# Spreading ids over the partitions by one-pass matmuls, and asking for weights ten halves ahead

## The chip, the cores and the metric

The kernel runs on all 8 cores of one Trainium2 chip. The batch of 2048 samples is split into 256 per core; no core speaks to another. The time is in device microseconds (us) of the slowest core. Three runs of the kernel before gave 195.76, 196.86 and 205.35 us, a median of 196.86. One of them was profiled apart from these: it took 196.59 us, of which the slowest core (core 4) shows a span of 195.0 us from its first to its last instruction.

## What is computed

Each sample has 40 ids, one per table, and each id picks a row of 64 numbers. All 780 pairs of rows are combined by a 64 x 64 matrix of weights of their own, the 780 scalars are joined with 16 dense numbers, and three layers give one number per sample:

```python
e = jnp.stack([tbl_0[ids[:, 0]], ..., tbl_39[ids[:, 39]]], axis=1)
p, q = e[:, rowidx], e[:, colidx]                    # all pairs i < j of 40
z = jnp.einsum('bie,fie,bif->bi', p, param, q)       # param is (64, 780, 64)
h = jnp.concatenate([z, dense_ctx], axis=1)
h = jnp.maximum(h @ W_top1 + b_top1, 0.0)            # 796 -> 512
h = jnp.maximum(h @ W_top2 + b_top2, 0.0)            # 512 -> 256
y = h @ W_top3
```

## The kernel before

Two tables form a couple; there are 20 couples, and `pT` holds each one turned, so that 128 partitions are 2 x 64 elements and the columns are the 256 samples. The kernel is written engine by engine, with semaphores between the engines; what stands in a queue runs in that order.

**Four looked-up couples.** Couples 0 to 3 have small tables of 1000 rows. Their rows aren't gathered but picked on TensorE by one-hot matrices. The ids of two tables come as one row of 512 numbers (`looked_ids`), one row for each couple on partitions 0, 32, 64 and 96. VectorE and ScalarE cast two rows each into `ids_as_floats` (L405, L336). Four matmuls (L529) spread each row over 125 partitions: the stationary operand is one row of `ones`, the moving operand the 512 ids, so each output row is a copy of the ids. ScalarE copies the result out of PSUM (`take_spread`, L294). VectorE (three of four, L385) and ScalarE (one of four, L305 and L313) turn it into 32 one-hot matrices of 125 x 512, and TensorE multiplies each with the tables, two matmuls of 64 x 256 for each one-hot (L435). Ahead of the spreading matmuls stand four matmuls of zeros, and behind them two (L522), whose results nobody reads.

**Sixteen gathered couples.** GpSimd issues 64 indirect transfers (L274), four to a couple, each followed by a small addition (L283) that spaces them out. TensorE turns a couple (two transposes, L449), ScalarE copies it to `pT` (L322). The semaphore `turned` counts these couples. The kernel's order puts the turn of a couple one or two halves ahead of the first half that needs it.

**The halves.** The pairs are cut into 50 batches of two halves. A half is four matmuls on TensorE (`bilinear`, L473) into one of three slots of PSUM, then one product on VectorE (L415); the semaphore `T_ready` counts the halves whose matmuls are done. Two batches at a time are then summed by eight matmuls each (`reduce`, L487). Behind the last half follow the three layers (L512, L552, L558).

**The weights.** The weights of two batches are one transfer of 512 KB (L251) into a ring of ten batches, issued by the SP queue, 25 in all. SP runs ahead until a wait stops it. Before the change the loads of batches 0 and 2 have no wait, those of 4, 6 and 8 wait until 1, 3 and 5 couples are turned (L247), and from batch 10 on a load waits until the batches whose place it takes are done, 16 halves ahead of its own first half (L249). The weights of the layers (L255 to L258) stand among the loads from batch 20 on.

Of the kernel before, what the change touches and what calls it, by code (L numbers as in the profile page):

```python
# [4 lines left out]

F32 = mybir.dt.float32
I32 = mybir.dt.int32
ALU = mybir.AluOpType
ACT = mybir.ActivationFunctionType
# [2 lines left out]
P = 128  # L12
# [12 lines left out]
LOOKED_ROWS, SLICE_ROWS, SPREAD_ROWS = 1000, 125, 112  # L25
# [3 lines left out]
T_SLOTS, W_RING, PROD_RING = 3, 10, 4  # L29
BATCHES_PER_LOAD = 2  # L30

SHARED = 4
EAGER_LOADS = 4
TOWER_AT = 20

WARM_UP, STAY_WARM = 4, 2
# [44 lines left out]
def units_of(h):  # L81
    return UNITS[UNITS_PER_HALF * h:UNITS_PER_HALF * (h + 1)]
# [11 lines left out]
def build(B, CTX, table_rows, H1, H2):  # L94
    nc = bass.Bass("TRN2", target_bir_lowering=False)

    def dram(name, shape, dt=F32, kind="ExternalInput"):
        return nc.dram_tensor(name, shape, dt, kind=kind).ap()
# [9 lines left out]

    ids_in = dram("ids", (P, BLOCKS, FIELDS), I32)
    looked_ids_in = dram("looked_ids", (len(LOOKED_COUPLES), 2 * B), I32)  # L110
    ctx_in = dram("ctx_t", (CTX, B))
# [6 lines left out]
    row_of_in = dram("row_of", (SLICE_ROWS, SLICES))  # L118
    out = dram("out_y", (1, B), F32, "ExternalOutput")

    ctx = ExitStack()
    with ctx:
        def sb(name, shape, dt=F32):
            return ctx.enter_context(nc.sbuf_tensor(name, shape, dt))

        def psum(name, shape):
            return ctx.enter_context(nc.psum_tensor(name, shape, F32))

        def sem(name):
            return ctx.enter_context(nc.semaphore(name))  # L130

        idx = sb("idx", [P, BLOCKS, FIELDS], I32)
        consts = sb("consts_sb", [P, P + 62 + 32])
# [5 lines left out]
        ctx_t = sb("ctx_sb", [CTX, B])  # L139

        looked_ids = sb("looked_ids_sb", [P, 2 * B], I32)
        ids_as_floats = sb("ids_as_floats", [P, 2 * B])
        ids_everywhere = sb("ids_everywhere", [P, len(LOOKED_COUPLES), 2 * B])
        looked_tables = sb("looked_tables", [P, len(LOOKED), SLICES, E])
        onehot = sb("onehot", [P, ONEHOTS, 2 * B])
# [6 lines left out]
        w2 = sb("w2_sb", [P, M1, H2])  # L152
        zeros = sb("zeros", [P, B])
        ones = sb("ones", [P, P])
        distance = sb("distance", [P, 2, 2 * B])
        started = sb("started", [P, 1])
        space = sb("space", [P, 2, SPACE])
# [14 lines left out]
        def T_slot(h):  # L172

            return T[:, HALF * (h % T_SLOTS):HALF * (h % T_SLOTS + 1)]
# [13 lines left out]
        spread = [T[:, 0:UNIT], T[:, UNIT:2 * UNIT], z[:, :], turn_bank[:, :]]  # L188
# [4 lines left out]
        looked_ids_loaded = sem("looked_ids_loaded")  # L193
        dve_floats_made = sem("dve_floats_made")
        act_floats_made = sem("act_floats_made")
        ids_spread = sem("ids_spread")
        spread_taken = sem("spread_taken")
        row_of_loaded = sem("row_of_loaded")
# [8 lines left out]
        ones_ready = sem("ones_ready")  # L207
# [3 lines left out]
        turned = sem("turned")  # L211
        p_ready = sem("p_ready")
        w_loaded = [sem(f"w_loaded{i}") for i in range(W_RING // BATCHES_PER_LOAD)]
        T_ready = sem("T_ready")
# [19 lines left out]
        @block.sync  # L234
        def _(sp):
            sp.dma_start(idx[:, :, :], ids_in).then_inc(ids_loaded, 16)
            for n in range(len(LOOKED_COUPLES)):
                for k in (2 * n, 2 * n + 1):
                    table = tables[LOOKED[k]].rearrange("(p t) e -> p (t e)", t=SLICES)
                    for rows in (slice(0, SPREAD_ROWS), slice(SPREAD_ROWS, SLICE_ROWS)):  # L240
                        sp.dma_start(looked_tables[rows, k, :, :].rearrange("p t e -> p (t e)"),
                                     table[rows]).then_inc(tables_loaded[n], 16)
            for b in range(BATCHES):
                n, rest = divmod(b, BATCHES_PER_LOAD)
                if not rest:
                    if EAGER_LOADS <= b < W_RING:
                        sp.wait_ge(turned, b - EAGER_LOADS + 1)  # L247
                    if b >= W_RING:
                        sp.wait_ge(T_ready, 2 * (b - W_RING + BATCHES_PER_LOAD))  # L249
                    at = b % W_RING  # L250
                    sp.dma_start(w[:, at:at + BATCHES_PER_LOAD, :].rearrange("p b c -> p (b c)"),  # L251
                                 param_in[n]).then_inc(w_loaded[at // BATCHES_PER_LOAD], 16)
                k = b - TOWER_AT
                if 0 <= k < W1_BLOCKS:
                    sp.dma_start(w1[:, k, :], w1_in[k]).then_inc(w1_loaded[k], 16)  # L255
                if k == W1_BLOCKS:
                    sp.dma_start(w2[:, :, :], w2_in).then_inc(tower_loaded, 16)
                    sp.dma_start(small[:, :], small_in).then_inc(tower_loaded, 16)  # L258
            sp.wait_ge(y_ready, 1)
            sp.dma_start(out, y_sb[:, :]).then_inc(y_stored, 16)  # L260
            sp.wait_ge(y_stored, 16)
# [111 lines left out]
        @block.vector  # L373
        def _(dve):
            def make_onehots(F):

                n = LOOKED_COUPLES.index(F)
                dve.wait_ge(spread_taken, n + 1)
                for t in range(SLICES):
                    i = SLICES * n + t  # L380
                    if i % SHARED == SHARED - 1:
                        continue
                    if i >= ONEHOTS and i % SHARED == 0:
                        dve.wait_ge(onehot_used, (i - ONEHOTS) // SHARED + 1)
                    dve.tensor_scalar(onehot[0:SLICE_ROWS, i % ONEHOTS, :],  # L385
                                      ids_everywhere[0:SLICE_ROWS, n, :],
                                      row_of[:, t:t + 1], None, ALU.is_equal).then_inc(onehot_made, 1)

            def couples_of(h):


                (a, a1), (c, c1) = [[m for m, _ in tiles] for tiles in units_of(h)]
                if a1 > a:
                    assert (a1, c, c1) == (a + 1, a + 2, a + 3), (h, a, a1, c, c1)
                    return pT[:, a:a + 4, :].rearrange("p (v t) n -> p t v n", t=2)
                assert a == a1 and c == c1 and a <= c, (h, a, c)
                if a == c:
                    return pT[:, a:a + 1, :].unsqueeze(1).broadcast_to([P, 2, 2, B])
                return pT[:, a:c + 1:c - a, :].unsqueeze(1).broadcast_to([P, 2, 2, B])

            dve.memset(ones[:, :], 1.0).then_inc(ones_ready, 1)
            dve.memset(zeros[:, :], 0.0).then_inc(zeros_ready, 1)  # L402
            dve.wait_ge(looked_ids_loaded, 16)
            for n in (0, 2):
                dve.tensor_copy(ids_as_floats[32 * n:32 * n + 1, :], looked_ids[32 * n:32 * n + 1, :]  # L405
                                ).then_inc(dve_floats_made, 1)
            dve.wait_ge(row_of_loaded, 16)
            for F in LOOKED_COUPLES:
                make_onehots(F)
            for h in range(HALVES):  # L410
                b, half = divmod(h, 2)
                dve.wait_ge(T_ready, h + 1)
                if half == 0 and b >= PROD_RING:
                    dve.wait_ge(reduced, b - PROD_RING + 1)
                dve.tensor_tensor(prod[:, b % PROD_RING, half, :, :, :],  # L415
                                  T_slot(h).rearrange("p (t v n) -> p t v n", t=2, v=UNITS_PER_HALF),
                                  couples_of(h), ALU.mult).then_inc(prod_ready, 1)

        @block.tensor
        def _(pe):  # L420
# [98 lines left out]
            def warm_up(times):  # L519

                for _ in range(times):
                    pe.matmul(T_slot(1)[:, 0:B], zeros[:, 0:P], zeros[:, :], start=True, stop=True)  # L522

            warm_up(WARM_UP)
            pe.wait_ge(ones_ready, 1)
            pe.wait_ge(act_floats_made, 2)
            pe.wait_ge(dve_floats_made, 2)
            for n in range(len(LOOKED_COUPLES)):
                pe.matmul(spread[n][0:SLICE_ROWS, :], ones[32 * n:32 * n + 1, 0:SLICE_ROWS],  # L529
                          ids_as_floats[32 * n:32 * n + 1, :], start=True, stop=True).then_inc(ids_spread, 1)  # L530
            warm_up(STAY_WARM)
            for F in TURN_AFTER.get(-1, ()):
# [100 lines left out]
```

## Time and profile before

| | core 4, the slowest |
|---|---|
| profiled execution | 196.59 us |
| span | 195.0 us |
| TensorE matmul busy | 189.2 us, 97% |
| VectorE busy | 131.1 us, 67% |
| GpSimd busy | 94.7 us, 49% |
| L473, 400 matmuls in 800 records | 98.0 us |
| L487, in 384 records | 46.2 us |
| L435, in 128 records | 16.0 us |
| L529, the spreading matmuls, in 8 records | 5.63 to 7.71 us of the span |

A matmul of 32-bit floats stands in the profile as two records, each with a weight load. Records overlap, so their durations don't add up to the span. On this core the column of TensorE's granted clock says 1.00 throughout; where the text speaks of the low level there, it goes by how fast weight loads and matmuls of one shape follow each other. The other cores are read too, because they open differently.

### The profile page before, as it was taken

How to read it: one execution, taken by the hardware profiler on the slowest of the kernel's cores; microseconds unless marked ns; L12 is line 12 of the kernel's file. 1: busy time of each engine (PE TensorE's matmuls, PEld its weight loads, DVE VectorE, ACT ScalarE, POOL GpSimd, SP SyncE). 2: the span in 40 equal slices, each digit the busy share in tenths (PEclk: the TensorE clock that was granted, in tenths of full speed). 3: DMA queues.
4: the chain of work that ended last, by engine and by line, in shares of the span. 5: the costliest groups of instructions: out<-in, count | busy, mean ns of one | idle time of the engine just before them, and what ended most of it. 6: DMA issues, size and time to landing. Idle time of an engine off the chain costs nothing.

```text
span 195.0 us, 3968 instructions; the slowest of 8 cores (191.4 to 195.0 us)
## 1 busy us (share of the span) xinstructions
PE 189.2 (97%) x1474; PEld 116.1 (60%) x1474; DVE 131.1 (67%) x128; ACT 27.6 (14%) x56; POOL 94.7 (49%) x130
## 2 busy tenths in 40 slices
PE   6999999999799999999999999999999999999995
PEld 5356675664465555665556665555765555678682
DVE  2399559767767789777798767798777789760000
ACT  4497510100000000100000000100001000010032
POOL 3789888888888889988888400000000000000000
DMA  5993013315942765673344302233212000000000
GB/s 60 283 296 98 22 36 115 131 18 137 376 155 66 232 232 166 193 207 114 128 129 127 124 16 98 108 108 109 91 46 85 0 0 3 0 3 0 0 0 0
DMA packets 8654, 20.05 MB, mean 103 GB/s; under 512 B 2239, under 2 KB 2384, under 8 KB 8636
## 3 DMA queue, kind: packets, MB, share of 16 engines
q1 hardware_dynamic: 6274, 17.56, 26.9%
q0 software_dynamic: 2048, 2.10, 5.8%
q8 instruction: 12, 0.20, 0.4%
q10 hardware_dynamic: 314, 0.14, 0.3%
q14 instruction: 6, 0.05, 0.1%
HBM read 19.80 MB, written 0.00 MB: 102 GB/s over the span
## 4 chain that ended last, share of the span: by engine, by line
PE 93%; DMA 3%; DVE 1%; issue 1%; ACT 0%; DVEq 0%; ACTq 0%; SPq 0%
PE T L473 47%; PE z L487 22%; PE T L435 8%; PE T L512 6%; DMA w<-param 3%; PE turn L449 3%; PE T L522 3%; PE T L552 2%; PE T L529 1%; PE z L494 1%; DVE prod L415 1%; PE T L558 1%; PE z L499 0%; ACT h L368 0%; ACT y_sb L371 0%
## 5 line engine op out<-in xcount | busy, mean ns | idle before, releaser
L415 DVE TENSOR_TENSOR prod<-T,pT 128x1024 f32<-128x1024 f32 x100 | 116.0, 1218 | 36.9 <-PE T L473 28.2
L473 PE MATMUL T<-pT,w 64*128 64x256 f32 x800 | 98.0, 389 | 1.7 <-DMA w<-param 1.5
L473 PEld LDWEIGHTS T<-pT,w 64*128 64x128 f32 x800 | 74.2, 186 | 30.1 <-issue 24.1
L274 POOL DMA_INDIRECT stage<-tbl,idx x64 | 61.4, 960 | 12.8 <-POOL space L283 9.4
L487 PE MATMUL z<-prod,consts_sb 128*32 128x512 f32 x384 | 46.2, 598 | 0.0
L283 POOL TENSOR_TENSOR space<-space 128x200 f32<-128x200 f32 x61 | 32.8, 538 | 1.1
L487 PEld LDWEIGHTS z<-prod,consts_sb 128*32 128x32 f32 x384 | 10.0, 109 | 22.3 <-issue 22.3
L322 ACT COPY pT<-turn 128x256 f32<-128x256 f32 x16 | 6.0, 372 | 101.6 <-PE turn L449 89.3
L435 PE MATMUL T<-onehot,looked_tables 125*64 125x256 f32 x128 | 16.0, 417 | 0.0
L385 DVE TENSOR_SCALAR onehot<-ids_everywhere,row_of_sb 125x512 f32<-125x512 f32 x24 | 13.6, 640 | 3.4 <-issue 3.4
L435 PEld LDWEIGHTS T<-onehot,looked_tables 125*64 125x64 f32 x128 | 9.8, 152 | 6.4 <-issue 2.4
L512 PE MATMUL T<-zs,w_sb 128*128 128x256 f32 x56 | 12.6, 383 | 0.0
L512 PEld LDWEIGHTS T<-zs,w_sb 128*128 128x128 f32 x56 | 10.5, 190 | 2.1 <-issue 0.7
L330 ACT COPY zs<-z 128x512 f32<-128x512 f32 (+1 forms) x4 | 2.1, 532 | 47.3 <-PE z L487 36.3
L449 PEld LDWEIGHTS turn<-consts_sb,stage 128*128 128x128 f32 x32 | 3.2, 141 | 7.8 <-issue 7.8
L522 PE MATMUL T<-zeros 128*128 128x256 f32 x12 | 5.8, 658 | 1.7 <-DVE zeros L402 1.7
L449 PE MATMUL turn<-consts_sb,stage 128*128 128x128 f32 x32 | 7.0, 301 | 0.0
L522 PEld LDWEIGHTS T<-zeros 128*128 128x128 f32 x12 | 3.7, 328 | 3.9 <-issue 3.2
L305 ACT ACTIVATE distance<-ids_everywhere,row_of_sb 125x512 f32<-125x512 f32 x8 | 5.3, 718 | 0.2
L313 ACT ACTIVATE onehot<-distance,ones 125x512 f32<-125x512 f32 x8 | 5.3, 709 | 0.0
L552 PE MATMUL T<-h,w_sb 128*128 128x256 f32 x16 | 3.7, 384 | 0.0
L552 PEld LDWEIGHTS T<-h,w_sb 128*128 128x128 f32 x16 | 3.0, 190 | 0.6 <-issue 0.2
(31 smaller groups left out, 24.7 us busy)
## 6 DMA issues: line engine op xcount, KB each, us to landing
w<-param SPq DMA_DIRECT2D x25, 512.0 KB
looked_tables<-tbl SPq DMA_DIRECT2D x8, 224.0 KB
w_sb<-w SPq DMA_DIRECT2D x7, 256.0 KB
stage<-tbl,idx POOLq DMA_INDIRECT x64
w_sb<-w SPq DMA_DIRECT2D x1, 512.0 KB
looked_tables<-tbl SPq DMA_DIRECT2D x8, 26.0 KB
consts_sb<-consts ACTq DMA_DIRECT2D x1, 111.0 KB
idx<-ids SPq DMA_DIRECT2D x1, 40.0 KB, 1.8
```

The source lines that it names most:

```text
L274: pool.indirect_dma_start(out=stage[:, n, c, x, :], out_offset=None, in_=tables[f][:, :], in_offset=bass.IndirectOffsetOnAxis(ap=idx[:, c, ...
L283: pool.tensor_tensor(space[:, 1, :], space[:, 0, :], space[:, 0, :], ALU.add).then_inc(spaced, 1)
L322: act.copy(pT[:, F, :], turned_values(F)).then_inc(p_ready, 1)
L385: dve.tensor_scalar(onehot[0:SLICE_ROWS, i % ONEHOTS, :], ids_everywhere[0:SLICE_ROWS, n, :], row_of[:, t:t + 1], None, ALU.is_equal).then ...
L415: dve.tensor_tensor(prod[:, b % PROD_RING, half, :, :, :], T_slot(h).rearrange("p (t v n) -> p t v n", t=2, v=UNITS_PER_HALF), couples_of( ...
L435: mm = pe.matmul(turned_values(F)[E * x:E * (x + 1), :], looked_tables[0:SLICE_ROWS, 2 * n + x, t, :], onehot[0:SLICE_ROWS, i % ONEHOTS, B ...
L449: mm = pe.transpose(turn[:, P * c:P * (c + 1)], stage[:, n, c, :, :].rearrange("p x e -> p (x e)"), ident)
L473: mm = pe.matmul(T_slot(h)[:, UNIT * t + B * v:UNIT * t + B * (v + 1)], w[rows, b % W_RING, cols], pT[rows, couple, :], start=True, stop=True)
L487: mm = pe.matmul(z[32 * v:32 * v + 32, :].rearrange("p (t n) -> p t n", t=2), sel(s), prod[:, b % PROD_RING, half, :, u, :], start=(s == 0 ...
L512: mm = pe.matmul(h1_sums[:, B * m:B * (m + 1)], w1[:, k, P * m:P * (m + 1)], zs[:, g, B * t:B * (t + 1)], start=(k == 0 and B * m % UNIT = ...
L522: pe.matmul(T_slot(1)[:, 0:B], zeros[:, 0:P], zeros[:, :], start=True, stop=True)
L552: mm = pe.matmul(h2_sums[m], w2[:, k, P * m:P * (m + 1)], h1[:, k, :], start=(k == 0), stop=(k == M1 - 1))
```

## The change

The spreading matmuls take operands of another type, `float32r`, which TensorE multiplies in one pass at a reduced precision; whole numbers under 1000 keep their value. For that `ids_as_floats` gets this type, and VectorE makes a copy of `ones` in it, `spreader`, ahead of its casts. TensorE waits for `spreader` instead of `ones`. All other matmuls stay as they are.

The waits of the loads of weights become one rule: from batch 4 on, the load of batches b and b+1 waits until the larger of 2(b - 5) and b - 3 halves are done. From batch 8 on that is ten halves ahead of its own first half, 2b. No load waits for `turned` any more.

```diff
-EAGER_LOADS = 4
+EAGER_LOADS, LOADED_AHEAD = 4, 5
...
-        ids_as_floats = sb("ids_as_floats", [P, 2 * B])
+        ids_as_floats = sb("ids_as_floats", [P, 2 * B], F32R)
...
+        spreader = sb("spreader", [P, P], F32R)
...
-                    if EAGER_LOADS <= b < W_RING:
-                        sp.wait_ge(turned, b - EAGER_LOADS + 1)
-                    if b >= W_RING:
-                        sp.wait_ge(T_ready, 2 * (b - W_RING + BATCHES_PER_LOAD))
+                    assert LOADED_AHEAD + BATCHES_PER_LOAD <= W_RING
+                    if b >= EAGER_LOADS:
+                        sp.wait_ge(T_ready, max(2 * (b - LOADED_AHEAD), b - EAGER_LOADS + 1))
...
             dve.memset(zeros[:, :], 0.0).then_inc(zeros_ready, 1)
+            dve.wait_ge(ones_ready, 1)
+            dve.tensor_copy(spreader[:, :], ones[:, :]).then_inc(spreader_ready, 1)
             dve.wait_ge(looked_ids_loaded, 16)
...
-            pe.wait_ge(ones_ready, 1)
+            pe.wait_ge(spreader_ready, 1)
...
-                pe.matmul(spread[n][0:SLICE_ROWS, :], ones[32 * n:32 * n + 1, 0:SLICE_ROWS],
+                pe.matmul(spread[n][0:SLICE_ROWS, :], spreader[32 * n:32 * n + 1, 0:SLICE_ROWS],
```

On SP, behind the loads of the tables, the kernel before has these loads of weights (L251) and of the layers' weights (`w_sb`, L255):

```order
L251 DMA w<-param 128x1024 x2
L251 DMA w<-param 128x1024 [waits turned] x3
L251 DMA w<-param 128x1024 [waits T_ready] x6
L255 DMA w_sb<-w 128x512 x2
L251 DMA w<-param 128x1024 [waits T_ready]
```

The changed kernel has at that place (its L255 is the load of weights, its L259 that of the layers):

```order
L255 DMA w<-param 128x1024 x2
L255 DMA w<-param 128x1024 [waits T_ready] x9
L259 DMA w_sb<-w 128x512 x2
L255 DMA w<-param 128x1024 [waits T_ready]
```

No transfer has moved in the queue; three of them wait for another semaphore, and all from the third on for another count.

VectorE opens before the change with two fills, the two casts of ids and the first one-hot:

```order
L401 MEMSET ones 128x128
L402 MEMSET zeros 128x256
L405 CAST ids_as_floats<-looked_ids_sb 1x512 [waits looked_ids_loaded]
L405 CAST ids_as_floats<-looked_ids_sb 1x512
L385 TENSOR_SCALAR onehot<-ids_everywhere,row_of_sb 125x512 [waits row_of_loaded,spread_taken]
```

and in the changed kernel:

```order
L405 MEMSET ones 128x128
L406 MEMSET zeros 128x256
L408 CAST spreader<-ones 128x128 [waits ones_ready]
L411 CAST ids_as_floats<-looked_ids_sb 1x512 [waits looked_ids_loaded]
L411 CAST ids_as_floats<-looked_ids_sb 1x512
L389 TENSOR_SCALAR onehot<-ids_everywhere,row_of_sb 125x512 [waits row_of_loaded,spread_taken]
```

The copy to `spreader` stands behind the two fills and ahead of the casts; the rest of VectorE's queue is as it was.

## Rows read from the trace of the kernel before

**Rows 1.** Span and mean granted clock by core, cores 0, 4 and 5

```profile
core 0: 194.5 us, clock 0.991
...
core 4: 195.0 us, clock 1.000
core 5: 191.4 us, clock 0.991
```

**Rows 2.** Page, core 4: engines of the chain that ended last, shares of span

```profile
PE 93%; DMA 3%; DVE 1%; issue 1%; ACT 0%; DVEq 0%; ACTq 0%; SPq 0%
```

**Rows 3.** That chain in order of time (start, us, what): its longest DMA

```profile
43.68 6.08 DMA w<-param
```

**Rows 4.** Timeline of core 4: start, us, engine, line, xcount [idle before <-releaser]

```profile
3.96 1.07 DVE L405 CAST ids_as_floats<-looked_ids_sb 1x512 f32<-1x512 int32 x2 [2.36 <-DMA looked_ids_sb<-looked_ids]
...
5.63 1.22 PE L529 MATMUL T<-ids_as_floats,ones 1*125 1x512 f32 x2
...
7.64 2.07 PE L522 MATMUL T<-zeros 128*128 128x256 f32 x4
...
9.64 15.98 PE L435 MATMUL T<-onehot,looked_tables 125*64 125x256 f32 x128
...
13.11 0.24 PEld L435 LDWEIGHTS T<-onehot,looked_tables 125*64 125x64 f32 x2 [0.19 <-issue]
13.54 11.63 PEld L435 LDWEIGHTS T<-onehot,looked_tables 125*64 125x64 f32 x108 [0.19 <-issue]
25.56 1.60 PEld L473 LDWEIGHTS T<-pT,w 64*128 64x128 f32 x16 [0.39 <-issue]
...
50.00 1.13 PE L473 MATMUL T<-pT,w 64*128 64x256 f32 x8 [1.55 <-DMA w<-param]
```

**Rows 5.** Lines L529 and L522 on core 4: ns min/median/max, first and last start

```profile
L529 PE MATMUL T<-ids_as_floats,ones x4: 1052/1119/1210, 5.6 to 6.6; 1*125 1x512 f32 x4
...
L522 PE MATMUL T<-zeros x12: 634/634/794, 1.7 to 9.1; 128*128 128x256 f32 x12
```

**Rows 6.** Timeline of core 1: L435, and from when on its loads close up

```profile
9.52 14.73 PE L435 MATMUL T<-onehot,looked_tables 125*64 125x256 f32 x128
...
10.85 12.94 PEld L435 LDWEIGHTS T<-onehot,looked_tables 125*64 125x64 f32 x120 [0.19 <-issue]
```

**Rows 7.** Timeline of core 0: spreading, first half, the turn that waits

```profile
5.79 0.70 PE L529 MATMUL T<-ids_as_floats,ones 1*125 1x512 f32 x2 [0.29 <-ACT ids_as_floats L336]
...
22.41 1.60 PEld L473 LDWEIGHTS T<-pT,w 64*128 64x128 f32 x16 [0.39 <-issue]
...
48.92 0.41 PE L449 MATMUL turn<-consts_sb,stage 128*128 128x128 f32 x2 [2.74 <-DMA stage<-tbl,idx]
```

**Rows 8.** Stretches of core 0: PE, PEld, DVE, ACT, POOL busy, PEclk, DMA share, GB/s

```profile
50.00:52.00 2.00, 2.00 (x13) 0.53 (x14) 1.03 (x1) 0.00 (x0) 1.75 (x3) 0.50 0.33 30
52.00:54.00 2.00, 2.00 (x14) 0.39 (x8) 0.19 (x1) 0.00 (x0) 1.73 (x3) 0.70 0.13 31
```

**Rows 9.** Timeline of core 5: first half

```profile
23.68 1.60 PEld L473 LDWEIGHTS T<-pT,w 64*128 64x128 f32 x16 [0.39 <-issue]
```

**Rows 10.** Timeline of SP's queue, core 0: three loads of weights at once

```profile
40.54 1.28 SPq L251 DMA_DIRECT2D w<-param  x3
```

**Rows 11.** Issue to landing on core 0: first the loads (L251), then the gathers (L274)

```profile
DMA to landing us min/median/max: 3.1/3.7/7.3
...
DMA to landing us min/median/max: 2.3/3.0/6.7
```

**Rows 12.** Timeline of GpSimd, core 0: last gather of the sixth and of the eighth couple

```profile
42.10 0.96 POOL L274 DMA_INDIRECT stage<-tbl,idx  x1 [0.16 <-POOL space L283]
...
55.42 0.96 POOL L274 DMA_INDIRECT stage<-tbl,idx  x1 [0.16 <-POOL space L283]
```

**Rows 13.** Timeline of core 4: turns of the sixth and the eighth gathered couple

```profile
51.06 0.44 PE L449 MATMUL turn<-consts_sb,stage 128*128 128x128 f32 x2
...
63.22 0.44 PE L449 MATMUL turn<-consts_sb,stage 128*128 128x128 f32 x2
```

More of the change, by code:

```diff
@@ L6 @@
 F32 = mybir.dt.float32
+F32R = mybir.dt.float32r
 I32 = mybir.dt.int32
@@ L195, in build @@
         act_floats_made = sem("act_floats_made")
+        spreader_ready = sem("spreader_ready")
         ids_spread = sem("ids_spread")
```

## The prediction

> **What bounds the kernel now.** I read the spans of all cores first, then the chain that ended last, the opening of several cores in the timeline, and then what each core waits for. TensorE is the bound: it holds 93% of core 4's chain [rows 2]. So the end moves only by what TensorE waits for, or does more slowly, and such places lie in the first 50 us.
>
> From the first half on, every core needs the same time once its waits are taken off. Core 5 starts its halves at 23.68 [rows 9] and spans 191.4 [rows 1]: 167.7 us. Core 4 starts at 25.56 and spans 195.0, 169.4 us, of which 1.55 is one wait for weights at 50.00 [rows 1, 4]: 167.9. Core 0 starts at 22.41 and spans 194.5, 172.1 us; 2.74 of it is a wait for a gather [rows 7], and behind that wait its granted clock is 0.50 for 2 us and 0.70 for 2 more [rows 8], about 2 x 0.5 + 2 x 0.3 = 1.6 us: 167.8. So the span of a core is **the start of its halves + 167.8 + its waits**. The cores that start late wait for weights, those that start early wait for a gather, and both ends come out near 195.
>
> The late cores are late because TensorE opens at its low level, 1.2 GHz. On core 4 two weight loads of L435 take 0.43 us up to 13.54, and from there 108 take 11.63, which is four in 0.43 [rows 4]. Its one-hot matmuls start at 9.64, so they run 3.9 us at half speed and lose 1.95 us. Core 1 has the same opening, but its loads close up at 10.85, 1.33 us after its start at 9.52 [rows 6], a loss of 0.67. Core 0 spreads at the high level, in records of 0.70 us against 1.22 [rows 4, 7].
>
> **Change 1, the spreading matmuls.** On core 4 they run from 5.63 until the zeros start at 7.64 [rows 4], 2.01 us; the four lie on four partition groups and run side by side, so this is the time of one matmul, in two records. Behind them stand two matmuls of zeros and then L435, which begins as soon as these end. At this level a record of 256 columns takes 634 ns and one of 512 takes 1052 [rows 5]: 418 ns for 256 columns, 1.63 ns a column, which is two cycles at 1.2 GHz. Two records stream 2 x 512 x 1.63 = 1.67 us. One pass needs at least one cycle a column, 0.42 us, and saves **1.25 us**. The trace shows no matmul of this type, so I bound it: at most those 1.25; if what remains is a record as today, 512 x 1.63 = 0.83; nothing, if it runs as before. I take 1.25, since one cycle is what the change's name says, and half a record is nearer to it than two. At the high level the same is worth 0.63.
>
> The zeros, ScalarE's copy out of PSUM and the first one-hots move ahead by as much; in order they stay. VectorE's copy to `spreader` costs nothing: ahead of its first cast VectorE sits idle 2.36 us for the ids [rows 4], and the copy stands in that gap. It would need the whole gap to delay a cast. TensorE's wait for it is over long before the wait for the casts, at 5.63, ends.
>
> **Change 1, the clock behind it.** A shorter piece of spreading changes what TensorE has done when L435 starts, and so perhaps when the clock rises. Bounds: nothing lost any more (gain 1.95), or still low until 13.54 with a start 1.25 us earlier (a further loss of 0.6). The two cores seen at this opening lose 1.95 and 0.67. I take the middle, 1.3, for the slowest core of the changed kernel, a gain of **0.65 us**: the spreading, which uses one row of the array in each group, becomes short, and the fuller work on both sides of it moves together.
>
> **Change 2, the loads.** On core 4 the load for batch 8 is asked for at 43.68, when the fifth couple is turned, and takes 6.08 us [rows 3], because those for 10 and 12, whose counts are long reached, are issued with it, as on core 0 [rows 10]. TensorE waits 1.55 us for it [rows 4]. Under the new rule it is asked for when six halves are done, ten ahead of its use, and the others follow four halves apart. Between the turns at 51.06 and 63.22 [rows 13] lie eight halves, 1.52 us each, so ten halves are 15.2 us, against a load's median of 3.7 us and longest of 7.3 [rows 11]. The wait goes: **1.55 us**. From batch 10 on the lead shrinks from 16 halves (24 us) to ten, which costs nothing as long as a load lands within 15 us. Behind a waiting load on SP stand only later loads and the layers' weights; these come six halves, 9 us, later, and are needed behind the last half only.
>
> Next in line is the gather, on early cores. Two things move there: the collision with three loads goes, and the halves start earlier. Core 0 issues the last gather of its eighth couple at 55.42 [rows 12]; at the median of 3.0 us [rows 11] it lands at 58.4. The turn is due 63.22 - 1.55 - 25.56 = 36.1 us after the start of the halves [rows 4, 13]; with a start at 22.41 - 0.63 = 21.8 that is 57.9. A wait of 0.5 us then stands there, and core 0 would end at 21.8 + 167.8 + 0.5 = 190.1, not last.
>
> **The sum.** Core 4: 195.0 - 1.25 - 0.65 - 1.55 = 191.55. The profiled execution has 196.59 for a span of 195.0, 1.6 more, so **193.1 us**. That execution lies 0.3 under the median of 196.86; against the median the change is -1.9%, at the edge of the 2% that a measurement can tell from no change here.
>
> **A rule against it.** With three loads in flight core 0's gather took 6.7 us where the fastest took 2.3 [rows 11]. By that row a gather waits behind loads, and spreading them out frees it. The Trainium skill (DMA: Bandwidth & Descriptors, Queues, rings and completion order) says that each DMA engine goes round between the queues it has work for, packet by packet. By that rule a gather would pass loads in another queue, and its lateness would have another cause, which stays. No other term hangs on it; it is rival D.
>
> **The rivals.**
> - **B, the clock no longer matters.** Core 4's 1.95 us go whole: 193.1 - 1.3 = **191.8 us**. For it: core 0 was at the high level already while spreading. Against it: core 4 ran zeros from 1.7 [rows 5] and was still low at 13.
> - **C, the clock rises later.** Still at 13.54: L435 runs low from 8.39 on, 5.15 us, and loses 2.6 instead of 1.95. Then 193.1 + 1.3 = **194.4 us**. The Trainium skill (TensorE: Matmul & The Clock Gate, Part 1) says that the low level is the default and activity releases it, and the change takes activity out. For it speaks that core 4's clock did not rise in 8 us of weak and broken work.
> - **D, gathers stay as late.** The sixth couple's, issued at 42.10 on core 0, lands 6.7 us later, at 48.8. The turn is due 51.06 - 1.55 - 25.56 = 23.95 us after the start [rows 13], at 45.75. The wait is 3.0 us, and the low clock behind it costs 1.6 again: 21.8 + 167.8 + 4.6 + 1.6 = **195.8 us**.
> - **E, the opening doesn't shorten.** The spreads run as before, or the first one-hot waits for something else; only the 1.55 goes: **195.0 us**.
> - **F, slower: the loads come late.** With ten halves of lead a load that takes over 15.2 us stalls TensorE. 21 loads have this lead; to be 2% slower (200.8 us) they would each have to stall it by 7.7 / 21 = 0.37 us, so land 15.6 us after issue. Against it: the longest took 7.3, and the new rule spreads them.
>
> **Chances.** The forecast 0.60, with its own range 192.2 to 194.0 (the spread at 0.83 instead of 1.25, the clock's loss 0.67 instead of 1.3 or a little more); B 0.15, C 0.10, D 0.07, E 0.05, F 0.03. Faster by over 2% is under 192.9: B and some 0.25 of the forecast's 0.60, **0.40**. Slower by over 2% is F, **0.03**. Within 2%: **0.57**. For 8 in 10 the range takes in most of B and C: **191.3 to 194.9**.
>
> **What the profile will show.** Change 1: one record for each spreading matmul, of 0.6 us or so at the low level, the zeros behind them at about 6.4 on a core like core 4, and L435 at 8.4. The clock: from which time on four weight loads of L435 follow in 0.43 us, near 11 on the latest core. Change 2: single loads on SP, six us apart, no wait of L473 for weights on any core, and gathers at 2.3 to 4 us. Every core's span should be its start of halves + 167.8 + what it still waits. The prediction is wrong if a core still waits for a gather over 2 us, if the first L435 starts later than 8.6 on the late cores, or if the halves alone take another time than 167.8.

## The result, and the profile after

The changed kernel takes **193.64 us** (median, 193.22 to 194.47) against 196.40 for the kernel before beside it; the ratio is 0.986, 95% interval 0.982 to 0.991, a gain that is clear of the noise and under 2%. Medians and ratios, here and below, leave out executions in a slower state, in which the cores of one die show a lower clock than the others (among the four of the kernel before that is the one of 205.35 us). A second set of five rounds, further down, gave 193.49 and 0.987 (0.985 to 0.990). The forecast was 193.1, in a range of 191.3 to 194.9. The profiled execution has 193.47 for a span of 191.9.

The page of the changed kernel, its first lines and the chain that ended last, answers to [rows 2] (L479 is what L473 was, L493 the reduction, L278 the gather, L287 the spacer between two gathers):

```profile
span 191.9 us, 3962 instructions; the slowest of 8 cores (190.7 to 191.9 us)
## 1 busy us (share of the span) xinstructions
PE 185.3 (97%) x1470; PEld 115.9 (60%) x1470; DVE 130.8 (68%) x129; ACT 27.2 (14%) x56; POOL 94.9 (49%) x130
...
PE 67%; POOL 24%; DMA 4%; issue 3%; ACT 0%; POOLq 0%; ACTq 0%
```

Before, TensorE held 93% of the chain. Now the chain of the slowest core runs back from a turn through one transfer (4%) into GpSimd's row of gathers (24%). The bound in the first 60 us has changed hands on this core, though narrowly: TensorE's wait for that transfer is 1.14 us.

What each core does, worked out from its timeline (L479's first weight load, the waits of L455 for a gather) and its span:

| core | start of halves | waits for gathers (which couple) | span | span - start - waits |
|---|---|---|---|---|
| 0 | 21.82 | 1.62 (sixth) | 190.8 | 167.4 |
| 1 | 23.96 | none | 191.3 | 167.3 |
| 2 | 21.72 | 1.76 (sixth) | 190.8 | 167.3 |
| 3 | 23.38 | 1.14 (eighth) | 191.9 | 167.4 |
| 4 | 23.08 | 0.79 (eighth) | 191.2 | 167.3 |
| 5 | 21.75 | 1.19 (sixth), 1.45 (eighth) | 191.8 | 167.4 |
| 6 | 23.49 | none | 190.7 | 167.2 |
| 7 | 24.00 | none | 191.3 | 167.3 |

No core waits for weights any more. The latest start fell from 25.56 [rows 4] to 24.00. The two longest spans are not those of the cores that open last (1 and 7), but of cores 3 and 5, which opened 0.6 and 2.2 us earlier and gave more than that back to gathers.

The opening of core 4, which was the slowest before: TensorE's matmuls, then its weight loads (start, duration, engine, line), against [rows 4]:

```profile
5.63 0.79 PE L535 MATMUL T<-ids_as_floats,spreader 1*125 1x512 f32 x2
...
6.36 2.08 PE L528 MATMUL T<-zeros 128*128 128x256 f32 x4
8.37 5.93 PE L441 MATMUL T<-onehot,looked_tables 125*64 125x256 f32 x46
```

```profile
9.28 0.24 PEld L441 LDWEIGHTS T<-onehot,looked_tables 125*64 125x64 f32 x2 [0.19 <-issue]
9.71 12.99 PEld L441 LDWEIGHTS T<-onehot,looked_tables 125*64 125x64 f32 x120 [0.19 <-issue]
23.08 1.08 PEld L479 LDWEIGHTS T<-pT,w 64*128 64x128 f32 x10 [0.39 <-issue]
```

The spreading is one record where there were two, the zeros follow at 6.36 instead of 7.64, the one-hots at 8.37 instead of 9.64, and the weight loads close up at 9.71 instead of 13.54. Core 7, the last to open, gets its ids later (VectorE casts them at 4.90, on core 4 at 3.63):

```profile
6.39 0.79 PE L535 MATMUL T<-ids_as_floats,spreader 1*125 1x512 f32 x2 [0.89 <-ACT ids_as_floats L340]
...
9.12 1.12 PE L441 MATMUL T<-onehot,looked_tables 125*64 125x256 f32 x4
```

And what cores wait for now: on core 3 the load is issued at 54.75 by SP, the eighth couple's last gather 0.32 us behind it, and the turn waits until 60.45 (GpSimd, SP and TensorE in the timeline):

```profile
54.75 0.33 SPq L255 DMA_DIRECT2D w<-param  x1
55.07 0.95 POOL L278 DMA_INDIRECT stage<-tbl,idx  x1 [0.16 <-POOL space L287]
...
60.45 0.41 PE L455 MATMUL turn<-consts_sb,stage 128*128 128x128 f32 x2 [1.14 <-DMA stage<-tbl,idx]
```

The gather took 5.25 us. On core 6 the sixth couple's last gather is issued 1.02 us ahead of a load; it landed in 2.82 us, and nothing waits:

```profile
41.67 0.96 POOL L278 DMA_INDIRECT stage<-tbl,idx  x1 [0.16 <-PE turn L455]
42.69 0.33 SPq L255 DMA_DIRECT2D w<-param  x1
```

Over the sixth and eighth couples of all cores: nine last gathers with a load issued up to 1.2 us ahead of them landed in 3.5 to 5.3 us (median 4.4), four with a load 0.8 us or more behind them in 2.4 to 3.1. The three left have a load 0.1 to 0.7 us behind them and landed in 3.7 to 4.0, so it seems that a load need not be issued first to slow a gather.

### The profile page after: what moved, and what is told of

It reads as the page before. It is cut to its first block, busy times and chain, and to the rows that moved or that the text cites. A ratio compares the mean times of both kernels' runs of the same rounds, so it can differ in the third digit from the quotient of the medians.

```text
span 191.9 us, 3962 instructions; the slowest of 8 cores (190.7 to 191.9 us)
## 1 busy us (share of the span) xinstructions
PE 185.3 (97%) x1470; PEld 115.9 (60%) x1470; DVE 130.8 (68%) x129; ACT 27.2 (14%) x56; POOL 94.9 (49%) x130
## 4 chain that ended last, share of the span: by engine, by line
PE 67%; POOL 24%; DMA 4%; issue 3%; ACT 0%; POOLq 0%; ACTq 0%
PE T L479 37%; PE z L493 18%; POOL stage L278 16%; POOL space L287 8%; PE T L518 7%; DMA stage<-tbl,idx 3%; PE turn L455 2%; PE T L558 2%; PE z L500 1%; DMA idx<-ids 1%; PE T L564 1%; PE z L505 0%; ACT h L372 0%; POOLq L286 0%; ACT y_sb L375 0%
## 5 line engine op out<-in xcount | busy, mean ns | idle before, releaser
L479 PE MATMUL T<-pT,w 64*128 64x256 f32 x800 | 97.5, 388 | 0.0
L479 PEld LDWEIGHTS T<-pT,w 64*128 64x128 f32 x800 | 74.2, 186 | 27.9 <-issue 21.8
L278 POOL DMA_INDIRECT stage<-tbl,idx x64 | 61.8, 965 | 12.9 <-POOL space L287 9.2
L493 PE MATMUL z<-prod,consts_sb 128*32 128x512 f32 x384 | 46.2, 598 | 0.0
L287 POOL TENSOR_TENSOR space<-space 128x200 f32<-128x200 f32 x61 | 32.7, 536 | 1.1
L493 PEld LDWEIGHTS z<-prod,consts_sb 128*32 128x32 f32 x384 | 10.0, 109 | 22.3 <-issue 22.3
L441 PE MATMUL T<-onehot,looked_tables 125*64 125x256 f32 x128 | 15.0, 382 | 1.4 <-ACT onehot L317 0.7
L441 PEld LDWEIGHTS T<-onehot,looked_tables 125*64 125x64 f32 x128 | 10.4, 136 | 5.9 <-issue 3.6
L455 PEld LDWEIGHTS turn<-consts_sb,stage 128*128 128x128 f32 x32 | 3.2, 140 | 9.0 <-issue 9.0
L455 PE MATMUL turn<-consts_sb,stage 128*128 128x128 f32 x32 | 7.0, 300 | 1.1 <-DMA stage<-tbl,idx 1.1
L528 PE MATMUL T<-zeros 128*128 128x256 f32 x12 | 4.9, 569 | 1.7 <-DVE zeros L406 1.7
L528 PEld LDWEIGHTS T<-zeros 128*128 128x128 f32 x12 | 3.2, 283 | 2.5 <-issue 1.9
```

The lines of the kernel that those rows point to most:

```text
L278: pool.indirect_dma_start(out=stage[:, n, c, x, :], out_offset=None, in_=tables[f][:, :], in_offset=bass.IndirectOffsetOnAxis(ap=idx[:, c, ...
L287: pool.tensor_tensor(space[:, 1, :], space[:, 0, :], space[:, 0, :], ALU.add).then_inc(spaced, 1)
L441: mm = pe.matmul(turned_values(F)[E * x:E * (x + 1), :], looked_tables[0:SLICE_ROWS, 2 * n + x, t, :], onehot[0:SLICE_ROWS, i % ONEHOTS, B ...
L455: mm = pe.transpose(turn[:, P * c:P * (c + 1)], stage[:, n, c, :, :].rearrange("p x e -> p (x e)"), ident)
L479: mm = pe.matmul(T_slot(h)[:, UNIT * t + B * v:UNIT * t + B * (v + 1)], w[rows, b % W_RING, cols], pT[rows, couple, :], start=True, stop=True)
L493: mm = pe.matmul(z[32 * v:32 * v + 32, :].rearrange("p (t n) -> p t n", t=2), sel(s), prod[:, b % PROD_RING, half, :, u, :], start=(s == 0 ...
```

## Experiments

**Each part alone.** e1 keeps the one-pass spreading and puts the old waits of the loads back; e2 keeps the new waits and spreads in two passes as before.

```
e1, load of weights:
-                    if b >= EAGER_LOADS:
-                        sp.wait_ge(T_ready, max(2 * (b - LOADED_AHEAD), b - EAGER_LOADS + 1))
+                    if EAGER_LOADS <= b < W_RING:
+                        sp.wait_ge(turned, b - EAGER_LOADS + 1)
+                    if b >= W_RING:
+                        sp.wait_ge(T_ready, 2 * (b - W_RING + BATCHES_PER_LOAD))
e2, spreading (ids in F32, no spreader):
-                pe.matmul(spread[n][0:SLICE_ROWS, :], spreader[32 * n:32 * n + 1, 0:SLICE_ROWS],
+                pe.matmul(spread[n][0:SLICE_ROWS, :], ones[32 * n:32 * n + 1, 0:SLICE_ROWS],
```

> The changed kernel with the waits of the loads as they were before (one-pass spreading alone). Theory: the halves start as in the changed kernel, at 21.7 to 24.0 us, but three loads again stand at once when the fifth couple is turned. Cores that start near 21.8 then wait 3 us or more for the sixth couple's gather and run at the low clock behind it (1.6 us), cores that start near 24 wait up to 1.5 us for weights; the slowest span comes to 193.5 to 195, 195 to 196.5 us in all, little under before. Rival (each part brings its own share): 196.6 less 1.9 us of the earlier start, 194.7 us.

> The kernel before with the new waits of the loads alone; the spreading is as before. Theory: the halves start as before, at 22.3 to 25.6 us, no core waits for weights, and the slowest core, a late one, ends near 25.6 + 167.8 = 193.4, 195.0 us in all; a saving of 1.5. Rival (the loads are the whole of it): the time of the changed kernel, 193.6 us. Second rival (a load that is asked for later costs something of its own): a wait of L473 for weights shows again.

e1: 196.6 us, ratio 1.002 (0.998 to 1.007). e2: 194.8 us, ratio 0.993 (0.989 to 0.997). In e1 the halves start at 21.7 to 23.7, as early as in the changed kernel, and the time is not measurably better: the turn of core 2 waits 2.49 us for its sixth couple, and core 3 for gather and weights (TensorE's turns on core 2; waits of core 3: total, times, longest):

```profile
48.08 0.41 PE L455 MATMUL turn<-consts_sb,stage 128*128 128x128 f32 x2 [2.49 <-DMA stage<-tbl,idx]
```

```profile
PE turn L455 <- DMA stage<-tbl,idx: 1.5, 1, 1.5
PE T L479 <- DMA w<-param: 0.5, 1, 0.5
```

That profiled execution, 194.83 us, is the fastest of e1. In the five others counted, 196.3 to 197.0, the slowest core shows a mean granted clock of 0.99, which is what 3.4 us at 1.2 GHz make of a span of 195; where in the span they lie is not on record. In the kernel before, cores 0 and 6 fell to 0.50 for 3.4 us behind their gather waits.

In e2 no core waits for weights and no gather wait sums to more than 1.1 us, but the low cores open as late as before; core 2 starts its halves at 25.43 and ends last, at 193.1:

```profile
9.65 15.85 PE L435 MATMUL T<-onehot,looked_tables 125*64 125x256 f32 x128
25.43 0.92 PE L473 MATMUL T<-pT,w 64*128 64x256 f32 x6
```

So neither part carries the gain: nothing measurable and 0.7% alone, 1.4% together. The time is the largest over eight cores, of which some are held by the opening and some by transfers. Either part alone shortens one kind of core and leaves the other.

**Where the loads stand among the gathers.** e3 asks for loads eight halves ahead instead of ten, e12 six; e11 is e3 again in five rounds, e10 the changed kernel itself in five rounds, as a measure for e9, e11 and e12.

```
-EAGER_LOADS, LOADED_AHEAD = 4, 5
+EAGER_LOADS, LOADED_AHEAD = 4, 4     (e3, e11; e12: 4, 3)
```

> The changed kernel with LOADED_AHEAD 4 instead of 5: loads are asked for 8 halves (12.2 us) ahead and 3 us later against the gathers. Theory (a gather lands late because a load was issued just ahead of it): on cores that start near 21.8 the sixth couple's last gather, 4.4 to 5.3 us in the changed kernel with its load 0.7 to 1.2 us ahead, lands in 2.4 to 3.2, and its wait of 1.2 to 1.8 us goes; these cores end near 189.5. The slowest is then a core that starts near 24.0: 191.4 span, 193.0 us. Rival (gathers are late by themselves, and queues pass each other): waits of 1 to 2 us for the sixth or eighth couple stay as they are. Second rival: eight halves are too few for a load and L473 waits for weights.

> The changed kernel itself, on the chip and beside the runs of the version with eight halves of lead and 160 elements. Theory: as at first, 193.2 to 194.5, median 193.6, ratio 0.985 to the kernel before; slowest either an early core with 1 to 2.6 us of gather waits or the core that opens last. Rival: on another chip gathers land sooner or the clock rises at other times, and the medians of the two versions are apart by less than 0.3 us or in the other order.

> The changed kernel with loads asked for eight halves ahead instead of ten, and the spacer as it was: the version that left the early cores 0.8 to 1.2 us of gather waits where the changed kernel leaves 1.1 to 2.6. Theory: where an early core with gather waits is the slowest, this version is faster by 0.5 to 1; where the slowest is the core that opens last, it is equal. Median 193.2, ratio to the kernel before 0.984. Rival: the slowest is nearly always the core that opens last, median 193.5 or more, no difference from the changed kernel (193.49 and 193.64 in its two sets).

> The changed kernel with loads asked for six halves ahead, 9.1 us at 1.52 a half. Loads landed in 3.0 to 9.0 us so far, so nearly all are there in time. Theory: the lateness of a gather comes from a load that is issued just ahead of it; three microseconds more between them leave the sixth couple's last gather (41.7 to 42.4) ahead of its load, so it lands in about 3 us and the early cores wait 0 to 0.6 there; no new wait of the halves for weights over 0.5; median 193.0 to 193.5. Rival: with 9.1 us of lead the first load that takes 8 to 9 us stalls the halves on some cores, 0.5 to 1.5 us each time, and the time is 194 or more.

e3: 193.42 us, ratio 0.982 (0.976 to 0.989). e10: 193.49, 0.987 (0.985 to 0.990). **e11: 192.54, 0.980 (0.978 to 0.983)**. e12: 193.51, 0.986 (0.983 to 0.990). The intervals of e10 and e11 don't touch: eight halves are better than ten, by 0.5% in the times and 0.7% in the ratios (the kernel before, measured beside each, was itself 0.3% apart). e11 and e12 stood beside the same runs of the kernel before, and there eight halves beat six by 0.5%. In e3 cores 0 to 3 open at 21.5 to 21.9 and wait 0.8 to 1.2 us in sum, where the changed kernel's cores with such starts (0, 2 and 5) wait 1.6 to 2.6; here core 0 for its sixth and eighth couple:

```profile
45.81 0.41 PE L455 MATMUL turn<-consts_sb,stage 128*128 128x128 f32 x2 [0.40 <-DMA stage<-tbl,idx]
...
58.73 0.41 PE L455 MATMUL turn<-consts_sb,stage 128*128 128x128 f32 x2 [0.73 <-DMA stage<-tbl,idx]
```

In e3 and e11 the slowest profiled core is the one that opens last (25.05 and 24.89), without any wait. In e11 one core waits at all, core 5, for 0.6 us; as no core of that execution opened ahead of 22.9, this alone says little, and the landings below say more. With six halves the waits are back, on core 4 twice:

```profile
46.51 0.41 PE L455 MATMUL turn<-consts_sb,stage 128*128 128x128 f32 x2 [0.93 <-DMA stage<-tbl,idx]
...
60.12 0.41 PE L455 MATMUL turn<-consts_sb,stage 128*128 128x128 f32 x2 [1.41 <-DMA stage<-tbl,idx]
```

That fells the theory written for e12, that three us more of distance free the gather, and shows what it had overlooked: loads are issued every four halves, so ten and six halves of lead put them on the same halves, and eight halves in the middle between. The last gathers of the sixth and eighth couple landed in a median of 4.0 and 4.1 us with ten halves (first and second trace), 3.9 with six, 2.8 and 2.7 with eight. Of these three leads, then, it is the place of the load among the gathers that counts, not the length of the lead. What exactly holds the gather is not settled: in e11 loads issued 1.05 to 2.6 us ahead of a gather left it at 2.3 to 3.3 us (one 3.4 us ahead at 4.0), where in the changed kernel three at 1.1 and 1.2 left it at 4.1 to 4.7.

**The spacing of the gathers.** e6 shortens the spacer, e7 does so with eight halves of lead and one matmul of zeros, e9 a little with eight halves.

```
-SPACE = 200
+SPACE = 96      (e6, e7; e9: 160)
```

> The changed kernel with the spacer between two gathers cut from 200 to 96 elements. Theory: the early cores wait for the sixth and eighth couple because eight gathers are issued 1.667 us apart, 13.3 us for a couple, against 12.2 us for eight halves. The spacer's sum takes 0.53 us now; at between half of that and no less, the distance is 1.40 to 1.67, and at 1.40 the sixth couple's last gather (the 24th) comes 5 us earlier. All waits for gathers go, each core spans its start of halves + 167.3, 189.0 to 191.3, and the time is near 192.7, set by the core that opens last. Rival: gathers that come closer together collide with the loads of weights and with the tables in the opening: they land as late, or the halves start 0.5 us or more later, and the time is 193.5 or more.

> The changed kernel with loads asked for eight halves ahead, one matmul of zeros behind the spreading and 96 elements in the spacer. Theory: no waits at all behind the start of the halves, and the low cores start 0.3 to 0.6 us earlier: latest start 23.6, span 190.9, time 192.4 (191.9 to 192.9), ratio 0.978. Rival: the latest start is that of a core whose ids land late or whose clock rises late, near 25, as on core 7 with loads eight halves ahead (25.05): 193.5 to 194, ratio 0.984, no better than the changed kernel.

> The changed kernel with loads asked for eight halves ahead and 160 elements in the spacer. From the two spacers seen (536 ns for 200 elements, 361 ns for 96) one of 160 takes 469 ns, so gathers come 1.60 us apart, and the last gather of the sixth couple is issued 1.4 us earlier, that of the eighth 1.9 us. Theory: with eight halves of lead alone the early cores still waited 0.4 to 0.8 us for those two couples; here no core waits for a gather, every core spans its start of halves + 167.3, and the slowest is the one whose halves start last: between 23.5 and 25.0 as in the kernels with one-pass spreading so far, so 192.4 to 194, median near 193.0, ratio to the kernel before 0.983 and to the changed kernel 0.997. Rival: a shorter spacer brings the die-wide stalls that 96 elements brought on cores 0 to 3 (204 to 223 us), 200 us or more.

(Four gathers make a couple, so the eight at 1.667 us in the text for e6 are two couples.) e6 took 225.42 us, e7 225.46 (medians of all executions), e9 204.14 (ratio 1.044, 1.036 to 1.051): cores 0 to 3 stalled, in all nine executions of e6 and e7, and core 3 in all six of e9, in one of them core 2 too. Cores 4 to 7 of the profiled executions did what the theory says. The spans and mean granted clock of e6:

```profile
core 0: 204.7 us, clock 0.992
...
core 3: 222.8 us, clock 0.946
core 4: 189.2 us, clock 1.000
core 5: 189.1 us, clock 1.000
core 6: 190.5 us, clock 1.000
core 7: 188.8 us, clock 1.000
```

On cores 4 to 7 of e6 and e9 no turn waits for a gather, and every span is the start of the halves + 167.3 (188.8 on core 7, which started at 21.49). In e6 the last gather of the sixth couple is issued at 37.8 to 38.5 there, some 3.7 us earlier, and landed in 2.4 to 2.5 us. So the early cores' waits hang on GpSimd's pace: four gathers 1.667 us apart are 6.67 us, four halves 6.08. But that pace could not be raised here: on core 3 of e9 the chain has four us that come from nothing its own trace shows, where ScalarE and VectorE stand and GpSimd goes on with its gathers:

```profile
23.11 4.28 another core or an unknown queue
```

Why cores 0 to 3 stall, and only they, is open. With 200 elements no kernel here stalls as long, but short stops of that look are there: on core 0 of e11 VectorE and ScalarE stand from 13.6 to 15.5 us while GpSimd goes on, the end of VectorE's wait comes from nothing the trace shows, and this core, whose weight loads closed up at 10.1, opened at 24.89 and was the slowest of that execution.

**The clock.** e5 leaves one matmul of zeros behind the spreading instead of two, e8 runs the four spreading matmuls three times over.

```
e5:
-WARM_UP, STAY_WARM = 4, 2
+WARM_UP, STAY_WARM = 4, 1
e8:
+            for again in range(3):
                 for n in range(len(LOOKED_COUPLES)):
                     mm = pe.matmul(spread[n][0:SLICE_ROWS, :], ...)
+                    if again == 2:
+                        mm.then_inc(ids_spread, 1)
```

> The changed kernel with one matmul of zeros behind the spreading instead of two. Theory: on cores at the low level the first one-hot matmul waited for the two zeros (core 4 of the changed kernel: zeros 6.36 to 8.44, one-hots from 8.37); with one it starts when the first one-hot is made, 1.38 us behind the end of the spread as on core 0 (6.13 to 7.51), so near 7.8; the halves of these cores start 0.3 to 0.6 us earlier; cores at the high level, which wait 0.3 us for the one-hot already, don't move; gather waits stay (1 to 2.6 us in sum on the early cores). The time is then 193.2, within 0.5 of the changed kernel's. Rival: with less work ahead of the one-hots the clock rises later, so that the weight loads of the one-hots close up later than 11.3 on the low cores or a high core falls back; starts near 24.5 or later, 194 or more.

> The changed kernel with its four spreading matmuls run three times in a row (each starts its sum anew), so that the spreading lasts 1.5 us at the high and 2.4 us at the low level, as the two passes of the kernel before did (1.4 and 2.4). Theory: it is the length of the weak work, not the type of the numbers, that decides what the clock does behind it: as before, several of the cores that spread at the high level fall back to 1.2 GHz at 8 to 9 us, and the loads of the one-hots close up only near 11 to 13.5 on the low cores; starts up to 25, time 194.5 or more by the opening. Rival: the clock follows something else (the type, or chance): no core falls back, the low cores rise between 9.7 and 11.3 as in the changed kernel, and starts are later only by the 1.0 us (high) and 1.6 us (low) that the repeats take, those behind the zeros included.

e5: 194.59 us in its one execution. On low cores the one-hots do start half a microsecond earlier, at 7.86 on core 4, held by VectorE's one-hot; but the weight loads close up at 13.01, where they did at 9.71:

```profile
6.36 1.22 PE L528 MATMUL T<-zeros 128*128 128x256 f32 x2
7.86 6.46 PE L441 MATMUL T<-onehot,looked_tables 125*64 125x256 f32 x34 [0.28 <-DVE onehot L389]
```

```profile
13.01 1.08 PEld L441 LDWEIGHTS T<-onehot,looked_tables 125*64 125x64 f32 x10 [0.15 <-issue]
```

Core 0, which spread at 2.4 GHz, fell back: granted clock 0.50 from 8.5 to 11.8 (stretch, busy time of PE, PEld, DVE, ACT, POOL, then the clock).

```profile
8.50:11.80 3.30, 3.30 (x20) 2.36 (x18) 3.30 (x7) 3.30 (x7) 2.94 (x5) 0.50 1.06 268
```

The halves start at 23.4 and 24.4 on cores 0 and 4, against 21.8 and 23.1 in the changed kernel; in e7, with one matmul of zeros too, cores 5 and 7 start them at 25.7 and 25.1. Of the eight cores of e5 and e7 that were at 1.2 GHz behind the zeros, three stayed there for 5.1 to 6.0 us of one-hots, the others for 1.7 to 3.0. With one pass and two zeros (changed kernel, e1, e3, e9 to e12) 30 cores were, and stayed for 1.3 to 3.0, one (core 7 of e3) for 4.3. That speaks for the rival. That the second matmul of zeros pays for itself is not shown: other cores of e5 opened early, the mean start of its eight is 22.9 as in the changed kernel, and it ran once. The slowest core of e5 was another, core 6, whose eighth couple came 1.94 us late and which ran the next 3.3 us at 0.51.

e8: 194.34 us in its one execution. The three repeats show what one matmul costs, on core 3 at 1.2 GHz:

```profile
5.49 0.79 PE L536 MATMUL T<-ids_as_floats,spreader 1*125 1x512 f32 x2
...
6.05 0.66 PE L536 MATMUL T<-ids_as_floats,spreader 1*125 1x512 f32 x2
...
6.48 0.66 PE L536 MATMUL T<-ids_as_floats,spreader 1*125 1x512 f32 x2
...
7.07 2.07 PE L528 MATMUL T<-zeros 128*128 128x256 f32 x4
```

The second and third start 0.43 us apart, for 512 columns 0.84 ns each, which is one cycle at 1.2 GHz. Three are therefore 1.6 us in all, not the 2.4 that the expectation wanted to reach (nor did the two passes before last 2.4: from 5.63 to 7.64 is 2.0 [rows 4]). No core fell back and the two low cores rose at 10.4 and 10.8, so the theory (the length of the weak work alone decides) got no support, but the length lies between that of the two kernels (0.7 and 2.0), and the question stays open. The latest start of e8, 25.44 on core 3, is no sign of the clock either: VectorE stood there for 1.01 us until 16.0, as on core 0 of e11. What the traces show without it: with the old spreading (before, e2 and e4) 13 of 24 cores left the spreading at 2.4 GHz, and 5 of them fell to 1.2; with one pass and two zeros 26 of 56 did, and 1 fell. On core 5 the same stretch before and after:

```profile
8.50:11.50 3.00, 3.00 (x18) 2.11 (x16) 3.00 (x6) 3.00 (x7) 2.65 (x5) 0.50 1.03 260
```

```profile
8.50:11.50 3.00, 3.00 (x31) 2.40 (x29) 2.62 (x6) 3.00 (x7) 2.79 (x4) 1.00 0.98 256
```

**A constant that moved.** Before, the two cores without waits (3 and 5) needed 167.7 us behind the start of their halves; the changed kernel's cores need 167.2 to 167.4. e4 is the kernel before with only VectorE's wait and copy, into a tile that nobody reads.

```
+            dve.wait_ge(ones_ready, 1)
+            dve.tensor_copy(spare[:, :], ones[:, :])
```

> The kernel before with nothing but one more wait and a 128x128 copy on VectorE behind its two fills (the copy goes to a tile that nobody reads). From the first half to the end the cores of before take 167.8 us, those of the changed kernel 167.4. In the trace of before every core has a product on VectorE near 111 to 115 us that starts 0.42 us late. Theory: that delay hangs on the place of the instruction in VectorE's queue, and two more instructions ahead move it to where it is hidden; start to end is 167.4 without waits here. Rival: the 0.4 comes with the loads or the gathers; start to end stays at 167.8 and the late product stays at its place.

196.03 us, and the cores of e4 without waits need 167.2 to 167.3. Core 4's products on VectorE near 111 to 116 us, before and in e4, and TensorE behind them before:

```profile
115.22 3.49 DVE L415 TENSOR_TENSOR prod<-T,pT 128x1024 f32<-128x1024 f32 x3 [1.73 <-PE T L473]
```

```profile
111.75 4.62 DVE L418 TENSOR_TENSOR prod<-T,pT 128x1024 f32<-128x1024 f32 x4 [1.36 <-PE T L476]
```

```profile
116.59 1.13 PE L473 MATMUL T<-pT,w 64*128 64x256 f32 x8 [0.20 <-DVE prod L415]
```

Before, one product begins 0.4 us late (1.73 instead of 1.36 of idle time), the same one on each core; with two more instructions ahead in VectorE's program it is on time. e2, which has the new waits of the loads and not the two instructions, keeps the delay on all eight cores, and e1, which has the old waits and the instructions, has it on none. That the two instructions do it is shown; why is not.

## Why the forecast came out, and which of its steps did not

The time lay 0.5 us above the forecast, inside its own range of 192.2 to 194.0. Step by step:

- **Change 1, the matmuls.** Right. Core 4's zeros start 1.28 us earlier (7.64 to 6.36); the forecast had 1.25. At 2.4 GHz, core 0's start 0.79 earlier (6.86 to 6.07), of which 0.16 is an earlier start of the spreading (5.79 to 5.63): 0.63, as said. One cycle a column is what e8 measured. VectorE's copy (0.16 us at 1.52) was hidden.
- **Change 1, the clock.** The direction was right and the size too small. Cores 4, 6, 1 and 7 run low for 1.3 to 2.2 us of one-hots, which costs half of it, 0.7 to 1.1, where the step took 1.3. What it did not see: three cores of before (2, 3 and 5) had fallen back behind the spreading, and no longer do, so the early cores gained up to 2.2 us of start (core 2: 23.90 to 21.72; core 5: 23.68 [rows 9] to 21.75) where the step gave them 0.63. The Trainium skill (TensorE: Matmul & The Clock Gate, Part 1) says that the low level is the default and activity releases it. Rival C took from it that the rise stays at 13.54 when the two passes go. On those four cores it came at 9.7 to 10.9. With the old spreading 6 of 11 low cores stayed low for 3.5 to 3.9 us of one-hots, with one pass 1 of 30 for more than 3.1. Where a matmul of zeros was taken out, 3 of 8 stayed low longer than any of these (e5 and e7).
- **The latest start.** The forecast has 25.56 - 1.25 - 0.65 = 23.66; the latest was 24.00, on core 7. Its ids landed 1.3 us later than core 4's and its spreading began 0.8 us later, which put the one-hots at 9.12, later than the 8.6 named as a sign of error.
- **Change 2, the loads.** Right: no wait for weights on any core, single loads five to eight us apart, and no load came late, so F fell.
- **The gathers: the step that failed.** "A wait of 0.5 us then stands there, and core 0 would end at 21.8 + 167.8 + 0.5 = 190.1, not last." The collision with three loads went, as said; a collision with one was left. The sixth couple, which the sum let pass at the median, landed 5.33 us after its issue on core 0 instead of 3.0, and the eighth took 4.7 and 5.3 on cores 5 and 3. The last core was not a late one at 191.55 but core 3 at 191.9, with 1.14 us for a gather; core 5, at 191.8, lost 2.64.
- **Rival D** was half of what happened: not 6.7 us and 195.8, but 3.5 to 5.3, and without the low clock behind the wait (granted clock 1.00 behind core 5's). The rule beside it was that of the Trainium skill (DMA: Bandwidth & Descriptors, Queues, rings and completion order), by which each DMA engine goes round between queues, packet by packet. The prediction took from it that a gather passes a load of another queue and that its lateness has another cause. That reading failed: gathers landed in a median of 4.4 us behind a load and in 2.4 to 3.1 well ahead of one, and moving the loads by two halves (e3, e11) moved the gathers. The rule itself is not contradicted, since taking turns with a load would slow a gather too; no run here shows packets of the two in turn.
- **Start + 167.8 + waits.** The form holds on every core to 0.1 us, the constant became 167.3 (e4). This 0.4 us was luck: without it the last core would span 192.3, 0.75 over the forecast's 191.55, and the profiled execution would be 193.9. The constant took back half of what the gathers cost.

So the gain from opening earlier went, on the early cores, into the wait that was next in line. The forecast had named that wait and priced it from a median; the rows that it quoted ran from 2.3 to 6.7.

## What to carry to other kernels

Where the time is the slowest of several cores with different limits, price the next wait on every kind of core with the slow end of its transfer, not the median: two changes that are worth nothing measurable and 0.7% alone were worth 1.4% together, and a third (eight halves for ten) another 0.5 to 0.7%. When a transfer is asked for by a count, its phase against other periodic transfers matters as much as its lead; try the step between two loads before a longer lead. And work that looks like padding can matter: a spacer of 200 elements kept a die from stalling here, and two matmuls of zeros may help the clock. Take such work away only by measurement.

## What the runs showed of the hardware that I had not expected

- A one-pass matmul of one row by 512 columns costs 0.43 us at 1.2 GHz and 0.23 at 2.4 behind another (e8); the rows of the first ones, with none before them, read 0.79 and 0.49.
- Gathers issued 1.49 or 1.60 us apart instead of 1.667 made cores 0 to 3, or core 3 alone, stall for 12 to 40 us in every execution, while cores 4 to 7 did not stall.
- Two small instructions at the start of VectorE's program removed a delay of 0.4 us some 110 us later, on every core.
